# Attention values as 32-column strips, softmax sums in matmuls of their own

**Trace summary.** One profiled execution on the slowest core, in us unless ns is written; L12 is line 12 of the kernel. 1 busy time (PEld: TensorE's weight loads), 2 busy tenths in 40 slices (PEclk: granted clock), 3 DMA queues, 4 the chain that ended last, 5 costly groups with the idle time before them and its releaser, 6 DMA issues.

```text
span 1412.8 us, 22402 instructions; the slowest of 8 cores (1406.5 to 1412.8 us)
## 1 busy us (share of the span) xinstructions
PE 1318.8 (93%) x7272; PEld 597.4 (42%) x7272; DVE 603.5 (43%) x1339; ACT 743.3 (53%) x802; POOL 43.8 (3%) x66
## 2 busy tenths in 40 slices
PE   3899999999999999899999999999999998987997
PEld 1444444444444444544444444444444444332333
DVE  5736455464311112544353443443533534333545
ACT  1322221221111110067888888787888887888772
POOL 1000000010000002000000000000000000000000
PEclk9999999999999999999999999999999999999999
DMA  9433242424334442000000100000000000007885
GB/s 252 109 51 83 53 99 36 99 42 64 49 83 93 80 92 52 16 16 1 16 1 1 31 1 1 16 1 16 1 1 16 1 1 16 1 8 181 228 206 155
DMA packets 31245, 80.22 MB, mean 57 GB/s; under 512 B 3744, under 2 KB 3872, under 8 KB 31008
## 3 DMA queue, kind: packets, MB, share of 16 engines
q1 hardware_dynamic: 23184, 50.37, 12.6%
q0 software_dynamic: 7520, 28.31, 12.4%
q10 hardware_dynamic: 432, 0.10, 0.0%
HBM read 90.31 MB, written 16.78 MB: 76 GB/s over the span
## 4 chain that ended last, share of the span: by engine, by line
PE 82%; ACT 7%; issue 5%; DVE 4%; DMA 2%; DVEq 0%; ACTq 0%; POOL 0%; SPq 0%; POOLq 0%
PE sc L454 16%; PE av L559 14%; PE sc L538 10%; PE pf L496 10%; PE sc L478 8%; PE pf L504 8%; PE av L454 8%; ACT ex L639 5%; PE pf L525 4%; PE av L478 4%; DVE avs L805 1%; DMA wgu<-wgu 1%; ACT rs L626 1%; DMA xo<-x_own 1%; ACT xn L589 1%
## 5 line engine op out<-in xcount | busy, mean ns | idle before, releaser
L639 ACT ACTIVATE ex<-sc,bias 128x1024 bf16<-128x1024 f32 x544 | 578.8, 1113 | 198.7 <-PE sc L538 196.8
L559 PE MATMUL av<-ex,vv 128*128 128x512 bf16 (+3 forms) x1280 | 285.5, 349 | 17.6 <-DVE avs L805 9.8
L454 PE MATMUL sc<-xn,wgu 128*128 128x512 bf16 x1024 | 230.5, 383 | 7.2 <-ACT xn L589 4.0
L538 PE MATMUL sc<-qq,kk 64*128 64x512 bf16 (+3 forms) x1280 | 193.1, 351 | 25.5 <-ACT ex L639 23.6
L496 PE MATMUL pf<-xn,wqk_s 128*128 128x512 bf16 x768 | 195.0, 381 | 7.4 <-DVE vv L752 5.5
L559 PEld LDWEIGHTS av<-ex,vv 128*128 128x128 bf16 x1280 | 117.2, 98 | 139.8 <-issue 43.1
L454 PEld LDWEIGHTS sc<-xn,wgu 128*128 128x128 bf16 x1024 | 100.2, 99 | 127.9 <-issue 12.4
L504 PE MATMUL pf<-wv,xn 128*128 128x256 bf16 x1024 | 131.9, 273 | 3.7 <-DVE vv L752 3.6
L538 PEld LDWEIGHTS sc<-qq,kk 64*128 64x128 bf16 x1280 | 56.2, 93 | 174.1 <-issue 167.6
L606 ACT ACTIVATE tg<-sc 128x512 f32<-128x512 f32 x64 | 38.3, 598 | 164.4 <-PE sc L454 164.4
L454 PE MATMUL av<-xn,wgu 128*128 128x512 bf16 x512 | 117.4, 383 | 1.2 <-ACT xn L589 1.2
(11 more groups left out here) (63 smaller groups left out, 739.2 us busy)
## 6 DMA issues: line engine op xcount, KB each, us to landing
wgu<-wgu POOLq DMA_DIRECT2D x24, 512.0 KB, 6.5
xo<-x_own SPq DMA_DIRECT2D x16, 512.0 KB, 16.1
xr<-x_oth SPq DMA_DIRECT2D x16, 512.0 KB, 6.6
g_spill<-ag SPq DMA_DIRECT2D x32, 256.0 KB, 3.2
gs<-g_spill SPq DMA_DIRECT2D x32, 256.0 KB, 6.9
xs<-x_t SPq DMA_DIRECT2D x32, 256.0 KB, 7.1
out_t<-os SPq DMA_DIRECT2D x32, 256.0 KB, 5.2
wd<-wd POOLq DMA_DIRECT2D x8, 768.0 KB, 9.0
```

The lines of the kernel that those rows point to most:

```text
L454: mm = tensor.matmul(dst, wgu[hc % 4][:, first + ec * 128:first + (ec + 1) * 128], xn_group(q)[:, ec, :], start=(ec == 0), stop=(ec == EC ...
L538: mm = tensor.matmul(sc[k % 2][:, hd * 512 + c0:hd * 512 + c0 + w], kk[p % 2][hd * 64:(hd + 1) * 64, slot * 128:(slot + 1) * 128], qq[p % ...
L559: mm = tensor.matmul(av[hd][:, q0:q0 + w], vv[p % 4][:, slot, hd * 64:hd * 64 + 128], ex[k % 4][:, hd * 512 + c0:hd * 512 + c0 + w], start ...
L639: scalar.activation(ex[k % 4][:], sc[k % 2][:], AF.Exp, scale=SM, bias=bias[:, NJ * p + j:NJ * p + j + 1]).then_inc(exp_done, 1)
```

**Starting point.**

| | before |
|---|---|
| time, median of 3 runs (lowest to highest) | 1414.93 us (1414.31 to 1417.35) |
| span of the profiled execution, slowest core | 1412.8 us |
| spans of the 8 cores in it | 1406.5 to 1412.8 us |
| mean granted TensorE clock of the cores | 0.992 to 0.996 |
| TensorE matmul busy | 1318.8 us (93%) |
| ScalarE busy | 743.3 us (53%) |
| VectorE busy | 603.5 us (43%) |

**Task.**

```python
xn = _layernorm(x, axis=-1)
# attention
q = split_heads(xn @ Wq) + pos[None, None]
k = split_heads(xn @ Wk) + pos[None, None]
v = split_heads(xn @ Wv)
scores = einsum('bhqd,bhkd->bhqk', q, k) * DIM_K ** (-0.5)
scores = where(causal_mask, -max, scores)
s = (einsum('bhqk,bhkd->bhqd', softmax(scores), v) -> B, S, E) @ Wo
# feed-forward; wg, wu, wd are the integer weights / 127
f = (silu(xn @ wg.T) * (xn @ wu.T)) @ wd.T
x = x + s * silu(f)
```

**Change tried.** The two value matmuls of a step become four matmuls of 32 weight columns, each into its own 32 partitions of one PSUM bank: strips 0 and 2 read the exponentials of head 0, strips 1 and 3 those of head 1, and the columns of `Wv` and rows of `Wo` are reordered to fit. The columns of ones are gone from `vv`, which holds 256 columns per key tile for a duo of pairs. The softmax sums are matmuls of their own, one batch later: `ones` of 32 columns times `ex`, the even step's two heads in strips 0 and 1 and the odd step's in strips 2 and 3 of a second bank. VectorE adds the two halves. There are eight `ex` buffers, freed by the sums. The fills of the last pair start one or two batches later. `STRIPS` is False, so projections stay 128x128.

```diff
+        wv=np.ascontiguousarray(columns(Wv[:, lanes], 256)).reshape(NP // 2, 128, 2 * E),
+        wo=np.ascontiguousarray(Wo[lanes]),
...
+def opens(k):
+    return is_first(k) or (STEP[k][2] == 1)
+
+
+def closes(k):
+    return is_last(k) or is_last(k + 1)
...
-for _q, _at in ((0, 7), (1, 15), (2, 24)):
+for _q, _at in ((0, 8), (1, 16), (2, 26)):
...
-    ex = [at(f"ex{i}", H + 57344 + 2048 * i, [1024]) for i in range(4)]
-    vv = [halves(at(f"vv{i}", a, [NT * 192]), NT)
-          for i, a in enumerate((H + 65536, H + 77824, WR, H + 94208))]
+    ex = [at(f"ex{i}", H + 57344 + 2048 * i, [1024]) for i in range(8)]
+    vv = [halves(at(f"vv{i}", a, [NT * 256]), NT) for i, a in enumerate((H + 73728, TA))]
+    un = [at(f"un{i}", WR + 8192 + 2048 * i, [512], F32) for i in range(2)]
...
-                            tensor.wait_ge(av_read, 2 * block_of(k))
+                            tensor.wait_ge(av_read, block_of(k))
...
-                        for hd in range(2):
-                            mm = tensor.matmul(av[hd][:, q0:q0 + w],
-                                               vv[p % 4][:, slot, hd * 64:hd * 64 + 128],
-                                               ex[k % 4][:, hd * 512 + c0:hd * 512 + c0 + w],
+                        for t in range(4):
+                            mm = tensor.matmul(av[32 * t:32 * t + 32, q0:q0 + w],
+                                               vv[p // 2 % 2][:, slot, p % 2 * 128 + 32 * t:p % 2 * 128 + 32 * t + 32],
+                                               ex[k % 8][:, t % 2 * 512 + c0:t % 2 * 512 + c0 + w],
                                                start=is_first(k), stop=is_last(k) and piece is pieces[-1])
                     mm.then_inc(av_done, 1)
 
+                def sums(ks):
+
+                    n = max(len(STEP[k][3]) for k in ks)
+                    for k in ks:
+                        if opens(k) and block_of(k) >= 1:
+                            tensor.wait_ge(sm_read, block_of(k))
+                    for idx in range(-n, 0):
+                        for k in ks:
+                            pieces = STEP[k][3]
+                            if idx < -len(pieces):
+                                continue
+                            _, q0, w, c0, _ = pieces[idx]
+                            for hd in range(2):
+                                t = 2 * (k % 2) + hd
+                                mm = tensor.matmul(sm[32 * t:32 * t + 32, q0:q0 + w], ones[:, 0:32],
+                                                   ex[k % 8][:, hd * 512 + c0:hd * 512 + c0 + w],
+                                                   start=opens(k), stop=closes(k) and idx == -1)
+                            if idx == -1:
+                                mm.then_inc(sm_done, 1)
+
                 for piece in FIRST:
...
                 for b in range(NBATCH):
                     scores(2 * b)
                     scores(2 * b + 1)
                     early = b >= 1 and is_last(2 * b - 2)
                     if early:
                         values(2 * b - 2)
+                    apart = b >= 2 and is_last(2 * b - 4)
+                    if apart:
+                        sums([2 * b - 4])
                     for unit, half in FILL[b]:
-                        fill(unit, half)
+                        fill(unit, half, STRIPS)
                     if b >= 1:
                         if not early:
                             values(2 * b - 2)
                         values(2 * b - 1)
+                    if b >= 2:
+                        sums([2 * b - 3] if apart else [2 * b - 4, 2 * b - 3])
                 values(NSTEP - 2)
                 values(NSTEP - 1)
+                sums([NSTEP - 4, NSTEP - 3])
+                sums([NSTEP - 2, NSTEP - 1])
...
+                def log_sum(blk):
+                    scalar.wait_ge(sm_read, blk + 1)
+                    scalar.activation(den[blk % 2][0:64, :], den[blk % 2][0:64, :], AF.Ln).then_inc(ln_done, 1)
+
+                def reciprocal(blk, half):
+                    scalar.wait_ge(ln_done, blk + 1)
+                    if half == 0 and blk >= 1:
+                        scalar.wait_ge(ao_done, blk)
+                    scalar.activation(rs[64 * half:64 * half + 64, :], den[blk % 2][0:64, :], AF.Exp,
+                                      scale=-1.0).then_inc(rs_done, 1)
...
-                    if k >= 4:
-                        scalar.wait_ge(av_done, k - 3)
-                    scalar.activation(ex[k % 4][:], sc[k % 2][:], AF.Exp, scale=SM,
+                    if k >= 8:
+                        scalar.wait_ge(sm_done, k - 7)
+                    scalar.activation(ex[k % 8][:], sc[k % 2][:], AF.Exp, scale=SM,
...
+                    if k >= 7 and is_last(k - 7):
+                        log_sum(block_of(k - 7))
+                    if k >= 8 and is_last(k - 8):
+                        reciprocal(block_of(k - 8), 0)
+                    if k >= 9 and is_last(k - 9):
+                        reciprocal(block_of(k - 9), 1)
...
-                        for i in range(2):
-                            op = vector.tensor_copy(
-                                vv[(2 * duo + i) % 4][:, c, :].rearrange("p (a b) -> p a b", a=3)[:, 0:3:2, :],
-                                src[:, i * 128:(i + 1) * 128].rearrange("p (a b) -> p a b", a=2))
-                        op.then_inc(fill_read, 1)
+                        vector.tensor_copy(vv[duo % 2][:, c, :], src[:, 0:256]).then_inc(fill_read, 1)
...
+                def values_out(k):
+                    blk = block_of(k)
                     vector.wait_ge(av_done, k + 1)
-                    if blk >= 1:
-                        vector.wait_ge(ao_done, blk)
-                    for hd in range(2):
-                        vector.tensor_copy(avs[hd][:], av[hd][:]).then_inc(av_read, 1)
+                    if blk >= 2:
+                        vector.wait_ge(ao_done, blk - 1)
+                    vector.tensor_copy(un[blk % 2][:], av[:]).then_inc(av_read, 1)
+
+                def sums_out(k):
+                    blk = block_of(k)
+                    d = den[blk % 2][0:64, :]
+                    vector.wait_ge(sm_done, k + 1)
+                    if blk >= 2:
+                        vector.wait_ge(rs_done, 2 * (blk - 1))
+                    vector.tensor_copy(d, sm[64:128, :]).then_inc(sm_copied, 1)
+                    vector.wait_ge(sm_copied, blk + 1)
+                    vector.tensor_tensor(d, sm[0:64, :], d, ALU.add).then_inc(sm_read, 1)
...
+                    vector.wait_ge(rs_done, 2 * (blk + 1))
+                    vector.wait_ge(av_read, blk + 1)
+                    vector.tensor_tensor(ao[:, p, j * 512:(j + 1) * 512], un[blk % 2][:], rs[:], ALU.mult
+                                         ).then_inc(ao_done, 1)
...
+                    if b >= 1 and is_last(2 * b - 2):
+                        values_out(2 * b - 2)
+                    if b >= 2 and is_last(2 * b - 4):
+                        sums_out(2 * b - 4)
                     for unit, half in FILL[b]:
                         if half != 0:
                             fill(unit)
-                    for k in steps[1:]:
-                        if is_last(k):
-                            if scaled < block_of(k):
-                                block_scaled(scaled)
-                                scaled += 1
-                            block_out(block_of(k), k)
+                    if b >= 1 and is_last(2 * b - 1):
+                        values_out(2 * b - 1)
+                    if b >= 2 and is_last(2 * b - 3):
+                        sums_out(2 * b - 3)
```

More of the change, by code:

```diff
@@ L50, in columns @@
         return w.reshape(EC, 128, E // n, n).transpose(2, 1, 0, 3)
+    lanes = np.arange(E).reshape(NP, 2, 2, 32).transpose(0, 2, 1, 3).reshape(-1)
     def hidden(w):
@@ L59, in host_inputs @@
                                  ).reshape(NP, 128, 2 * E),
-        wv=np.ascontiguousarray(columns(Wv, 256)).reshape(NP // 2, 128, 2 * E),
-        wo=np.ascontiguousarray(Wo),
+        wv=np.ascontiguousarray(columns(Wv[:, lanes], 256)).reshape(NP // 2, 128, 2 * E),
+        wo=np.ascontiguousarray(Wo[lanes]),
         wgu=np.ascontiguousarray(np.stack([hidden(wg), hidden(wu)], axis=2)
@@ L152, in pair_pieces @@
     return out
+STRIPS = False
 MORE = [3, 5, 11, 20, 22, 30]
@@ L249, in build_program @@
     qq = [at(f"qq{i}", H + 49152 + 4096 * i, [OWN]) for i in range(2)]
-    ex = [at(f"ex{i}", H + 57344 + 2048 * i, [1024]) for i in range(4)]
-    vv = [halves(at(f"vv{i}", a, [NT * 192]), NT)
-          for i, a in enumerate((H + 65536, H + 77824, WR, H + 94208))]
+    ex = [at(f"ex{i}", H + 57344 + 2048 * i, [1024]) for i in range(8)]
+    vv = [halves(at(f"vv{i}", a, [NT * 256]), NT) for i, a in enumerate((H + 73728, TA))]
+    un = [at(f"un{i}", WR + 8192 + 2048 * i, [512], F32) for i in range(2)]
     wv = [at(f"wv{i}", a, [2 * E]) for i, a in enumerate((WR + 12288, H + 90112))]
     pos = at("pos", XR, [S])
```

(123 more changed lines are left out.)

**Estimate beforehand.** TensorE was taken to bound the attention stage in most batches. From 1414.9 us, 14 off for values and sums, 5 off for copies and 1 added for the longer final chain gave 1397 us, range 1380 to 1425.

**Outcome.** Run time went up by 1.0%.

The changed kernel takes 1429.38 us (median of 4 runs, 1427.89 to 1430.95) against 1415.06 us for the kernel before on the same chip: a ratio of 1.0102, 95% interval 1.0090 to 1.0114. It is slower by 14.3 us. Some executions of a kernel, whichever kernel it is, fall into a second and slower state; every median, ratio and difference in this document is of the other, fast ones.

The account below looks back on a forecast made before the run.

Parts of the forecast that it names:

- One copy instead of two frees the value bank, about 5 us: Value bank in PSUM: the 9.8 us that value matmuls waited for copies falls by about half; with fill-bank copy, about 5 us.
- Values and sums cost 0.76 us instead of 0.86: TensorE, each batch: three strip passes of 0.215 us plus 0.12 replace four full-width passes; 0.10 us less, 27 us in 272 batches.
- the feared case: TensorE strips: gaps make each group cost 0.33 us, 0.13 us more per batch, about 1450 us; chance of slower 0.20.
- In regular batches TensorE needs 2.54 us and ScalarE 2.23: Attention stage: scores 0.70, fill 0.98, values 0.86 us on TensorE against two exponentials; shedding helps only down to about 2.3 us.
- I keep about 14 of the 27 us: Attention batches: of the 27 us TensorE sheds over 272 batches, about 14 us were expected to shorten the kernel.
- the discount: Cut from 27 to 14 us: narrow pieces gain little, block ends switch shape more, nothing gained where ScalarE nears its limit.
- Changes of shape: TensorE, batches in which a block ends: one or two more switches of matmul shape, some 6 us in all.

**Why the prediction failed.**

The prediction was 1397 us, a gain of 18; measured were 1429.4, a loss of 14.

**The main cause.** The changed kernel loses 21.6 us to a new wait that the prediction didn't look for. The softmax sums have one bank, which VectorE must empty before TensorE can open the next block, and in VectorE's queue the scaling of an older block stood ahead of it. Once in each pair of heads that scaling waited for a reciprocal that ScalarE had yet to make; TensorE then stood still for 2.4 us, and in most pairs its granted clock was 0.50 (1.2 GHz) for the next 3.4 us. With nothing changed but the order of these two VectorE operations the kernel took 1407.8 us instead of 1429.4, and was 0.6% faster than the kernel before. Pairs of heads show the two parts: 96.0 us without the wait, 97.8 with it, 99.4 when the clock falls too.

**"One copy instead of two frees the value bank, about 5 us."** This is the step that failed. The values' wait did fall, from 9.8 to 1.6 us, more than forecast. But the sums got a bank of their own, with a copy, an addition and a place in VectorE's queue of their own, and the prediction put the wait for that bank at nothing. It was 19.7 us, and with the emptying moved to the front of the queue 5.0 us. The prediction counted how long the copy takes and not what stands ahead of it.

**"Values and sums cost 0.76 us instead of 0.86."** Right. Values start 0.44 us before the sums and the sums 0.32 us before the scores, 0.76 us in all. From start to start the values took 0.95 us before, but the fill ahead of them grew from 0.88 to 0.97 us, so that the work of a batch shrank by the 0.10 us of the forecast. Groups of four 32-column strips follow each other at about 0.22 us, and the feared case, 0.33 us for each group and 1450 us in all, did not come.

**"In regular batches TensorE needs 2.54 us and ScalarE 2.23."** Wrong as a measure of work. The 0.70 us put down for scores held a wait: with nothing to wait for the same four matmuls take 0.54 us, and then fill and values of before add up with them to 2.37 us. Yet batches of before took 2.49 us (mean of four regular batches in three pairs): neither engine's work fills a batch, and each waits for the other in part of it. TensorE's work went to 2.27 us, batches to 2.27 and 2.60 in turn, 2.44 on average: 0.05 us gained of 0.10. Two kernels that leave part of the result out show that both engines hold the pace. With nearly all of the sums' work left out of regular batches only the 2.27 fell, to 2.07 (12 us off); with 1/8 of the exponentials left out only the 2.60 fell, to 2.39 (about 24 us off).

**"I keep about 14 of the 27 us."** Too much was kept. With the wait gone the kernel took 8.7 us less than the kernel before (1407.8 against 1416.5 us on that chip), which is half of the 18 that all terms together should give. One loss was not in the discount. ScalarE's logarithm and reciprocals of a finished block came two or three steps later than before, and so just behind the batches with two fill pieces, which used to hide them. With four of the six double fills of a pair moved one batch later, on top of the new order, the kernel took 1395.5 us, about 11 us less. That this is close to the forecast 1397 doesn't bear the forecast out: it took two changes that the forecast didn't have.

**Changes of shape.** With the projections as strips too, and the wait left in, the kernel took 1418.3 us, 11 us less than the changed one. Mixed shapes cost something, but with them kept and the wait removed the kernel is faster than before, so they are not the cause.

**What to carry to other kernels.**

When a result moves to a bank of its own, walk through the queue of the engine that empties it: what stands ahead of that operation, and what does it wait for in turn? An operation that nobody needs soon must not stand ahead of one that frees a bank. When two engines take turns at the limit, shedding work on one gains only a part of it, here about half; and work that was hidden behind a long stretch of the other engine must move together with that stretch.

**What the hardware showed.**

- A gap of 2.4 us on TensorE, in a stage where it is otherwise busy for nine tenths of the time, mostly cost more than itself: in 32 of 40 pairs the granted clock then fell to 0.50 for 3.4 us, which added 1.6 us to the 1.8 of the wait. In the other 8 the same gap left the clock alone. With the projections as strips too, a gap of 2.5 us at the same place was followed by a fall in only 19 of 40 pairs. The traces don't show what decides it.
- Four matmuls of 128x32 weights, each streaming 512 columns, run side by side at the price of one of 128x128: 0.22 us a group when groups follow each other. Among the values two strips read the same exponentials; among the sums each of the four reads its own.
- A change of shape costs TensorE about 0.1 us: from the last matmul of the fill to the first strip of the values it is 0.31 us, from the last group of sums to the scores 0.32 us, where matmuls of 512 columns of one shape follow each other at 0.21 to 0.22 us.
